# The last feed-forward of a two-layer decoder: two masked variants per token in place of eight adapter experts

## The edit

Each token gets two variants in place of eight. The index of its first and its second best expert is turned into masks over the 128 rank rows (8 experts by 16 ranks): the first mask, and the second less the first. The rank inputs times a mask, in a high and a low part (`am`), are multiplied by the weights `Bg` and `Bu` of all experts at once, in three fp32r products per bank. The six blocks of these weights are loaded once at the start of the program by 16 loads, and split once. The down ranks take three fp32r products over all 128 rank columns and no column groups, one PSUM bank per choice and half; the router's weight, spread over the ranks and zero for all experts but the chosen one, is multiplied in at the end. The products with `Wd`, before between the variants for one half of the tokens, now all stand after the loop. The weights of blocks 0 and 1 are split earlier, ahead of the second convolution layer.

```diff
-EH = NE1 // 2
-VAR = NE1 + 1
+VAR = 1 + TOP1
...
+A_BANKS = (5, 6, 7, 0)
+def lora(k):
+    return k % (2 * VAR) >= 2
+def rank_index(k):
+    return 4 * (k // (2 * VAR)) + k % (2 * VAR) - 2
+def place(j):
+    return 2 * VAR * (j // 4) + j % 4 + 2
...
-            astk = sb_last("astk", [P, 2, NE1, TOK], F32R)
-            bstk = sb_last("bstk", [P, 2, LOW], F32R)
-            adp = sb_last("adp", [P, 2, NE1, 32])
-            with ExitStack() as stacking:
-                ahl = stacking.enter_context(nc.sbuf_tensor("ahl", [P, 2, 2, HALF], F32R))
-                selp = stacking.enter_context(nc.sbuf_tensor("selp", [P, NE1, 2, P], F32R))
-            HF = sb_last("HF", [P, 2, 6, 512])
+            am = sb_last("am", [P, 2, TOP1, 2, TOK], F32R)
+            ahl = sb_last("ahl", [P, 2, 2, TOK], F32R)
...
+            sp.dma_start(bd[:], w_bd).then_inc(bd_in, 16)
+            for e in range(NE1):
+                rows = w_low[:, 0:RANK, :].rearrange("f r (w e c) -> w e r f c", w=2, e=NE1)
+                for w in range(2):
+                    sp.dma_start(lowB[RANK * e:RANK * (e + 1), :, w, :], rows[w, e, :, :, :]).then_inc(lowb_in, 16)
...
+            def split_ffn1(f, slot):
+                pool.wait_ge(ring_in[slot], 8 * (NH + NB0 + f - slot) + 16)
+                pool.wait_ge(ad_in[slot], 8 * (f - slot) + 16)
+                if f >= 2:
+                    pool.wait_ge(f_adp, 4 * (f - 1))
+                else:
+                    pool.wait_ge(u_done, 2 * NB0)
+                pool.tensor_copy(ringh[:, slot, 0:F_RING], ring[:, slot, 0:F_RING]).then_inc(hi_done, 1)
+                pool.wait_ge(hi_done, NH + NB0 + f)
+                pool.tensor_tensor(ringl[:, slot, 0:F_RING], ring[:, slot, 0:F_RING],
+                                   ringh[:, slot, 0:F_RING].bitcast(F32), ALU.subtract).then_inc(w_split, 1)
...
+            pool.wait_ge(lowb_in, 32 * NE1)
+            pool.wait_ge(xt_act, 17)
+            pool.tensor_copy(blh[:], lowB).then_inc(b_hi, 1)
+            pool.wait_ge(b_hi, 1)
+            pool.tensor_tensor(bll[:], lowB, blh[:].bitcast(F32), ALU.subtract).then_inc(b_split, 1)
+            for m in range(TOP1):
+                pool.wait_ge(mask_evac, m + 1)
+                for c in range(2):
+                    half = slice(c * HALF, (c + 1) * HALF)
+                    for w in range(2):
+                        pool.wait_ge(a_lo, 2 * c + w + 1)
+                        pool.tensor_tensor(am[:, w, m, 1, half], ahl[:, w, 1, half].bitcast(F32), maskT[:, m, half],
+                                           ALU.mult).then_inc(am_lo, 1)
+            split_ffn1(2, 0)
+            for q in range(TOP1):
+                pool.wait_ge(picked, q + 1)
+                pool.tensor_copy(wrep[q], (hit1, rest1)[q][:].rearrange("p b e -> p (b e)").unsqueeze(2)
+                                 .broadcast_to([P, B * NE1, RANK])).then_inc(wrep_done, 1)
...
             def high_input(n):
+                c, w = n // 2, n % 2
...
+                act.activation(ahl[:, w, 0, c * HALF:(c + 1) * HALF], bank[:, A_BANKS[n], :], ACT.Copy, scale=SCALING)\
+                    .then_inc(a_hi, 1)
+            def silu1(k):
+                act.wait_ge(gate1_done, k + 1)
+                if k >= 2:
+                    act.wait_ge(f_mul, k - 1)
+                act.activation(SF[:, k % 2, :], bank[:, GATE[k % 2], :], ACT.Silu).then_inc(f_silu, 1)
+            def high_hidden(j):
+                act.wait_ge(f_mul, place(j) + 1)
+                if j >= 4:
+                    act.wait_ge(f_adp, j - 3)
+                act.activation(HSh[:, j % 4, :], HS[:, j % 4, :], ACT.Copy).then_inc(h_hi, 1)
...
+            high_input(2)
+            high_input(3)
+            silu1(0)
+            silu1(1)
+            for m in range(TOP1):
+                act.wait_ge(mask_psum, 2 * m + 2)
+                act.activation(maskT[:, m, :], bank[:, 6 + m, :].bitcast(BF16), ACT.Copy).then_inc(mask_evac, 1)
+            for k in range(2, 2 * VAR * FB):
+                silu1(k)
+                if lora(k - 1):
+                    high_hidden(rank_index(k - 1))
+            high_hidden(4 * FB - 1)
...
+                c, q = 1 - n // 2, n % 2
+                act.wait_ge(wt_psum, n + 1)
+                act.activation(WT[:, q, c * HALF:(c + 1) * HALF], bank[:, q, :], ACT.Copy).then_inc(wt_evac, 1)
...
             def low_input(n):
+                c, w = n // 2, n % 2
...
-                dve.tensor_tensor(ahl[:, n % 2, 1, :], bank[:, n, :], ahl[:, n % 2, 0, :].bitcast(F32),
-                                  ALU.subtract).then_inc(a_lo, 1)
+                half = slice(c * HALF, (c + 1) * HALF)
+                dve.scalar_tensor_tensor(ahl[:, w, 1, half], bank[:, A_BANKS[n], :], SCALING,
+                                         ahl[:, w, 0, half].bitcast(F32), ALU.mult, ALU.subtract).then_inc(a_lo, 1)
...
+            low_input(2)
+            low_input(3)
...
+            for b in range(B):
+                ins = dve.max(top8[:, b, :], we1[:, b, :])
+            link(ins)
+            for b in range(B):
+                ins = dve.max_index(idx8[:, b, :], top8[:, b, :], we1[:, b, :])
+            link(ins)
+            link(dve.tensor_copy(idxf[:], idx8[:]))
+            iota1 = cst[:, C_IOTA:C_IOTA + NE1].unsqueeze(1).broadcast_to([P, B, NE1])
+            iotar = iota1.unsqueeze(3).broadcast_to([P, B, NE1, RANK])
+            def expert_is(q):
+                return idxf[:, :, q:q + 1].broadcast_to([P, B, NE1])
+            for q in range(TOP1):
+                at = expert_is(q).unsqueeze(3).broadcast_to([P, B, NE1, RANK])
+                ins = dve.tensor_tensor(maskrep[:, q, :, :, :], iotar, at, ALU.is_equal)
+                if q == 0:
+                    ins.then_inc(mrep_done, 1)
+            link(ins)
+            dve.wait_ge(mrep_done, 1)
+            dve.tensor_tensor(maskrep[:, 1, :, :, :], maskrep[:, 1, :, :, :], maskrep[:, 0, :, :, :], ALU.subtract)\
+                .then_inc(mrep_done, 1)
+            def hidden(k):
+                f, c = k // (2 * VAR), k % 2
+                if lora(k):
+                    j = rank_index(k)
+                    if j >= 4:
+                        dve.wait_ge(h_lo, j - 3)
+                    h = HS[:, j % 4, :]
+                else:
+                    h = hbase[c][f]
+                dve.wait_ge(f_silu, k + 1)
+                dve.wait_ge(up1_done, k + 1)
+                dve.tensor_tensor(h, bank[:, UP[c], :], SF[:, c, :], ALU.mult).then_inc(f_mul, 1)
+            def low_hidden(j):
+                dve.wait_ge(h_hi, j + 1)
+                dve.tensor_tensor(HSl[:, j % 4, :], HS[:, j % 4, :], HSh[:, j % 4, :].bitcast(F32), ALU.subtract)\
+                    .then_inc(h_lo, 1)
+            def masked_high(m, c):
+                dve.wait_ge(mask_psum, 2 * m + 1)
+                half = slice(c * HALF, (c + 1) * HALF)
+                for w in range(2):
+                    dve.tensor_tensor(am[:, w, m, 0, half], ahl[:, w, 0, half].bitcast(F32),
+                                      bank[:, 4 + m, :].bitcast(BF16)[:, half], ALU.mult).then_inc(am_hi, 1)
+            hidden(0)
+            hidden(1)
+            for m in range(TOP1):
+                for c in range(2):
+                    masked_high(m, c)
+            for k in range(2, 2 * VAR):
+                hidden(k)
+                if lora(k - 1):
+                    low_hidden(rank_index(k - 1))
...
+            for q, into in ((0, hit1), (1, rest1)):
+                link(dve.tensor_tensor(into[:], iota1, expert_is(q), ALU.is_equal))
+                link(dve.tensor_tensor(into[:], into[:], we1[:], ALU.mult))
+                dve.tensor_tensor(into[:], into[:], r1[:].unsqueeze(2).broadcast_to([P, B, NE1]), ALU.mult)\
+                    .then_inc(picked, 1)
+            for k in range(2 * VAR, 2 * VAR * FB):
+                hidden(k)
+                if lora(k - 1):
+                    low_hidden(rank_index(k - 1))
+            low_hidden(4 * FB - 1)
...
-            dve.wait_ge(f_wd, FB)
-            for c in range(2):
-                dve.wait_ge(wt_evac, c + 1)
-                dve.tensor_tensor(HB[:, c, :], bank[:, 6 + c, :], SF[:, c, :], ALU.mult).then_inc(dw_done, 1)
-            norm(5, bd_done, [3, 4, 1, 2], first_bank=2, lead=1)
+            dve.wait_ge(h_lo, 4 * FB)
+            for c in (1, 0):
+                dve.wait_ge(wt_evac, 4 - 2 * c)
+                half = slice(c * HALF, (c + 1) * HALF)
+                for q in range(TOP1):
+                    ins = dve.tensor_tensor(HS[:, 2 * c + q, :], bank[:, 4 + 2 * q + c, :], WT[:, q, half], ALU.mult)
+                link(ins)
+                dve.tensor_tensor(HS[:, 2 * c, :], HS[:, 2 * c, :], HS[:, 2 * c + 1, :], ALU.add).then_inc(dw_done, 1)
+            norm(5, bd_done, [3, 4, 1, 2], first_bank=0, lead=1)
...
+            def logits1(j):
+                pe.wait_ge(xt_act, 18 + 2 * j)
+                for b in range(4 * j, 4 * j + 4):
```

(177 more changed lines are left out.)

191 lines of the change are left out of this document (11 added, 180 removed).

## The computation

```python
# 1,024 tokens, D = 256, DFF = 704, E = 8 experts, K = 2, R = 16, SCALING = 2
gate_base = xf @ Wg.T
up_base = xf @ Wu.T
base_out = silu(gate_base) * up_base @ Wd.T
probs = softmax(xf @ Wr.T)
topw, topi = top_k(probs, K)
expert_w = sum(one_hot(topi, E) * topw[..., None], axis=1)
for e in range(E):
    g_lora = xf @ Ag[e].T @ Bg[e].T * SCALING
    u_lora = xf @ Au[e].T @ Bu[e].T * SCALING
    h = silu(gate_base + g_lora) * (up_base + u_lora)
    acc = acc + h @ Ad[e].T @ Bd[e].T * SCALING * expert_w[:, e:e + 1]
out = layernorm(x + base_out + acc)
```

## The kernel as it stood

| before | |
|---|---|
| time, median of 3 executions | 942.18 us (941.83 to 942.44) |
| profiled execution, its own time | 944.01 us |
| span of its trace | 942.1 us |
| TensorE matmul busy | 872.3 us (93%) |
| VectorE busy | 615.7 us (65%) |
| ScalarE busy | 398.9 us (42%) |
| GpSimd busy | 279.2 us (30%) |
| first product of the last feed-forward (rank inputs) | at 758.0 us |
| first stacking product (selection matrix) | at 769.4 us |
| adapter products (`bd`) | 928.8 to 932.5 us |

### Its profile

One profiled execution on the slowest core, in us unless ns is written; L12 is line 12 of the kernel. 1 busy time (PEld: TensorE's weight loads), 2 busy tenths in 40 slices (PEclk: granted clock), 3 DMA queues, 4 the chain that ended last, 5 costly groups with the idle time before them and its releaser, 6 DMA issues. The chain is left out here.

```text
span 942.1 us, 13581 instructions
## 1 busy us (share of the span) xinstructions
PE 872.3 (93%) x4394; PEld 621.6 (66%) x4394; DVE 615.7 (65%) x1149; ACT 398.9 (42%) x899; POOL 279.2 (30%) x255
## 2 busy tenths in 40 slices
PE   6899999999796899999999799999879699999995
PEld 5788888888343588888888684544534376555554
DVE  4767666676799745445444758888559988555554
ACT  4455555455312323233233415777620046455442
POOL 3122122130297222222220361110068460243300
PEclk9999999999798899999999999999979979999999
DMA  7101101102013011111110300000001014021001
GB/s 287 45 24 45 45 22 45 45 23 62 12 51 100 23 35 51 35 51 51 34 51 17 123 1 1 1 1 1 2 9 47 11 46 151 1 68 50 1 1 45
DMA packets 22321, 40.29 MB, mean 43 GB/s; under 512 B 2592, under 2 KB 13984, under 8 KB 21024
## 3 DMA queue, kind: packets, MB, share of 16 engines
q1 hardware_dynamic: 22272, 39.66, 13.2%
HBM read 38.60 MB, written 1.05 MB: 42 GB/s over the span
## 5 line engine op out<-in xcount | busy, mean ns | idle before, releaser
L1372 PE MATMUL bank<-xTh,ringh 128*128 128x512 f32 x420 | 178.5, 425 | 6.3 <-DVE xTl L1075 3.1
L1374 PE MATMUL bank<-xTh,ringl 128*128 128x512 f32 x420 | 166.9, 397 | 0.0
L1373 PE MATMUL bank<-xTl,ringh 128*128 128x512 f32 x420 | 166.9, 397 | 0.0
L1372 PEld LDWEIGHTS bank<-xTh,ringh 128*128 128x128 f32 x420 | 80.7, 192 | 23.3 <-issue 6.1
L1374 PEld LDWEIGHTS bank<-xTh,ringl 128*128 128x128 f32 x420 | 79.7, 190 | 18.6
L921 ACT ACTIVATE SF<-bank 128x512 f32<-128x512 f32 x108 | 64.5, 598 | 60.9 <-DVE HF L1349 30.6
L1373 PEld LDWEIGHTS bank<-xTl,ringh 128*128 128x128 f32 x420 | 80.1, 191 | 13.8
L1349 DVE TENSOR_TENSOR HF<-bank,SF 128x512 f32<-128x512 f32 x96 | 63.6, 688 | 34.9 <-PE bank L1795 31.0
L834 ACT ACTIVATE arena<-bank 128x512 f32<-128x512 f32 x48 | 28.7, 598 | 126.7 <-PE bank L1374 126.7
L1154 DVE TENSOR_TENSOR arena<-bank,arena 128x512 f32<-128x512 f32 x48 | 33.2, 692 | 64.7 <-PE bank L1582 64.7
L522 POOL CAST ringh<-ring 128x768 fp32r<-128x768 f32 x15 | 12.5, 834 | 153.0 <-DMA ring<-w_attn 135.9
(11 more groups left out here) (231 smaller groups left out, 2042.4 us busy)
## 6 DMA issues: line engine op xcount, KB each, us to landing
ring<-w_moe SPq DMA_DIRECT2D x24, 256.0 KB, 2.7
lowraw<-w_low SPq DMA_DIRECT2D x6, 1024.0 KB, 6.0
ring<-w_attn SPq DMA_DIRECT2D x15, 384.0 KB, 3.1
toep<-toep SPq DMA_DIRECT2D x32, 128.0 KB, 2.1
outring<-w_down SPq DMA_DIRECT2D x24, 128.0 KB, 2.1
outring<-wo_attn SPq DMA_DIRECT2D x16, 128.0 KB, 2.0
ring<-w_ffn SPq DMA_DIRECT2D x6, 256.0 KB, 5.1
wq<-w_attn SPq DMA_DIRECT2D x1, 1344.0 KB, 12.5
```

Of the source, the lines that this page charges most:

```text
L1372: pe.matmul(o, ringh[:, slot, wc], xTh[:, k, halves[j]], start=(k == 0), stop=False)
L1373: pe.matmul(o, ringh[:, slot, wc], xTl[:, k, halves[j]], start=False, stop=False)
L1374: ins = pe.matmul(o, ringl[:, slot, wc], xTh[:, k, halves[j]], start=False, stop=(k == DK - 1))
```

## On the chip

New time over old: 0.9505, so faster.

| | before | after |
|---|---|---|
| time, median | 942.31 us (941.83 to 944.28, 4 runs) | 895.44 us (894.86 to 898.41, 4 runs) |
| ratio, after to before | | 0.9505, 95% interval 0.948 to 0.9531 |
| span of the trace | 942.1 us | 894.2 us |

The account below looks back on a forecast made before the run. TensorE was taken to bound the kernel where the change acts: first block to 786, five blocks 70 us and last down products 2 us, 860 with small waits, 897 with the tail, 898 with early loads; range 889 to 910.

Parts of the forecast that it names:

- TensorE is the limit, and a block will take 14.0 us (60 products of 0.233 us): Hidden loop: 24 base, 24 masked and 12 down products per block, VectorE and ScalarE needing about 7 us each.
- The feared end near 965 us: Strongest way to end slower: waits leave TensorE at half clock, 360 products take 155 us from 768.6; slower got 0.02.
- The stacking stage, 17 us, goes, and some 3 us of mask transposes come back: Ahead of the hidden loop: 17 us of stacking products removed, only 32 small bf16 transposes, about 3 us, return.
- The first block follows GpSimd, about 1.06 us per low part, to 786: First block: masked products follow GpSimd's eight low parts, about 1.06 us each, and end near 786.
- The base products begin at 768.6: Start of the first block: base products run from 768.6 to 774, before the masks are formed.
- The loop ends at 860: Hidden loop's end: 786 + 72 = 858, or 860 with small waits, against 915.6 before: 56 us less.
- small waits: Hidden loop: allowance that moves its forecast end from 858 to 860.
- About 37 us after the loop, some 10 more than before: Tail, 860 to 897: down base 21.1 us, transposes 3, adapter products 3.5, last half's normalization and store about 9.
- Sixteen early loads cost 1 us: Early in the kernel: sixteen small loads, 0.47 us of issue each, may delay the third head by 1 us.

## Review

### Why the prediction was right, and where it missed

The forecast was 898 us, range 889 to 910; measured were 895.44 us. The main cause of the outcome is the number of variants: a token's two variants leave TensorE far fewer products than eight experts did. With that alone changed in the kernel before (two of its experts run, six left out, all else kept), it took 884.47 us in place of 942.61, and its hidden loop 69.8 us in place of 128.4. The changed kernel gets 46.9 us and not that experiment's 58.1. Its blocks (each 128 of the 704 hidden columns) take 13.87 us, against 11.58 us in that experiment and 21.15 us before, because a masked sum needs three products where a stacked one needed one, and the down ranks need twelve where two packed groups did. It saves most of the stacking stage in return, so that stacking, masks and loop together took 90.4 us against 88.3 in the experiment; and the tail is 7.7 us longer than there, because half of the products with `Wd` moved into it.

**TensorE is the limit, and a block will take 14.0 us (60 products of 0.233 us).** Right: 13.87 us, and no idle time of TensorE from 788.33 to 859.91 us. Doing every silu and every VectorE product twice added 3.5 and 3.8 us of work to a block and 0.38 us of time; leaving out 8 of the 60 products took 1.61 us away. The feared end near 965 us, with TensorE at half clock through the loop, did not come: the granted clock was 1.00 from 769.52 to 859.91 us. (Its terms, 768.6, 155 and 37, add up to 961.)

**The stacking stage, 17 us, goes, and some 3 us of mask transposes come back.** The stage took 17.9 us before. Block 0 with its masks now took 18.8 us, 4.9 us over a later block, so 4.9 us came back and not 3: the transposes took 2.2 us, and TensorE was idle for 2.9 us of the block (15.93 us busy of 18.81), waiting for the masks and the low parts. The base products of block 0 hide the rest of the work on the masks.

**The first block follows GpSimd, about 1.06 us per low part, to 786.** The mechanism was right, a size was off: eight low parts took 9.93 us, 1.24 us each. The price had been read from an operation with fp32 inputs; the new one takes a bf16 mask, and whether this makes the difference no run shows. TensorE waited 0.16 to 0.61 us ahead of seven of the eight third products of a masked sum, which take GpSimd's low parts. The last two of them in the timeline:

```profile
784.74 0.39 PE L1801 MATMUL bank<-am,bll 128*128 128x512 f32 x1
785.73 0.50 PE L1804 MATMUL bank<-am,blh 128*128 128x512 f32 x1 [0.61 <-POOL am L703]
786.07 0.39 PE L1800 MATMUL bank<-am,blh 128*128 128x512 f32 x1
786.30 0.40 PE L1801 MATMUL bank<-am,bll 128*128 128x512 f32 x1
787.30 0.50 PE L1804 MATMUL bank<-am,blh 128*128 128x512 f32 x1 [0.60 <-POOL am L703]
```

The masked products ended near 787.6. The later waits of 0.6 us go with two slower low parts: the median was 1.17 us, the slowest 1.61 us.

**The base products begin at 768.6.** They began at 769.5, although this execution had reached the normalization 2.1 us earlier. The step that failed is the tacit one that the way in, from ScalarE's first normalizing operation to the first base product, would stay as it was: it grew from 16.9 to 19.2 us. Of these 2.3 us, TensorE's idle time is 0.3 us (1.46 to 1.79), and its busy time for the same 73 products is 2.0 us (15.43 to 17.38): the clock was at 0.50, 1.2 GHz, for 13.5 us (751.5 to 765.0), and for 6.7 us in the kernel before (753.5 to 760.2). The forecast also left out GpSimd's split of the adapter weights, which ran beside VectorE's last normalizing operations and low parts. TensorE waited 0.85 us for a normalizing operation there; for the low parts, which took 5.73 us for four, it did not wait. With the split begun after them the way took 13.7 us, but with the split in its place it took anything from 16.7 to 19.2 us in five executions, so how much of the growth is the split's stays open.

**The loop ends at 860.** Measured 859.9, but the hit is partly luck: a later start and a slower first block (1.6 us in sum) against 2 us of "small waits" that the loop didn't have. That the start was only 0.9 us late is luck too, as everything ahead had run 2.1 us faster.

**About 37 us after the loop, some 10 more than before.** 34.3 us, 7.8 more: 20.7 us of down base (forecast 21.1), 1.7 us of transposes (3), 3.5 us of adapter products (3.5) and 8.3 us of normalization and store (9). The terms stood as forecast, none of them too small. The down base that left the loop came back here at its full price: the loop is as long as its products, and these were no longer among them.

**Sixteen early loads cost 1 us.** Not confirmed. They take 10.7 us to issue and the third head's weights did come later, but that head was not reached later: in this execution it was 2.5 us further ahead. With the loads moved to a later stage the kernel took 897.15 us (893.68 to 898.50), with the same ratio to the kernel before beside it (0.9501 and 0.9505). How far the third head had come follows the clock of the execution; the size of the term is below the spread, and its sign can't be given. The 16 loads took 0.67 us each to issue, not 0.47.

In sum: -2.1 us to the entry, +2.3 in it, -55.8 in stacking and loop, +7.8 behind, together -47.9 in the span (-46.9 in the medians).

### What to carry to other kernels

Where an engine has no idle time, count its operations in the stage and multiply by the distance between two starts: this gave the new block within 1%, and tells at once that more precise forms (three fp32r products for one sum) eat part of what a smaller algorithm gives. A stage that vanishes may leave part of its latency behind: here the first block's base products covered the work on the masks but for 2.9 us. (Choosing the masks earlier might cover these too; no run tried it.) And where a forecast leaves out a background operation because it will end in time, look at which engine runs beside it.

### What the runs showed of the hardware

VectorE waited for a whole operation of GpSimd and was not merely slowed by a share. In the changed kernel GpSimd's split ran from 755.54 to 759.03 us; of VectorE's four low parts the first, begun beside it, took 3.92 us (755.66 to 759.58), and the other three, begun after it, 1.88 us together. At the start of the kernel before it was the same: GpSimd from 23.35 to 25.55, VectorE's operation from 23.80 to 26.10, 2.30 us in place of 0.68. Both ended 0.55 us after GpSimd's. The Trainium skill ("SBUF — State Buffer", section "SBUF: two separate sides") has the two engines share a pair of ports under an exclusive lock, for VectorE's operations with two SBUF inputs among others, and the one that starts first keeps it for its whole operation; by that rule VectorE waits for the end of GpSimd's operation, which had started first in both cases, and both traces agree. A mean over such a group (5.73 us for four) hides that one operation has waited for all.

Among the kernels with the new code, the spread ahead of the change goes with the pace of TensorE and not with its waits. The six reached the same point at 749.19 to 755.75 us; TensorE's busy time up to there, for the same 3,610 products, went from 697.95 to 705.55 us, its idle time only from 49.9 to 51.3 us. The way from there to block 0 took 16.7 to 19.2 us in five of them with the same code: 18.6 to 19.2 us in four, where the clock averaged 0.64, and 16.7 us in one, where it averaged 0.80. In the two kernels with the old code the idle time differed as well (52.7 and 47.8 us).

Packing in column groups was cheap: a group of four fp32 products of 32 columns by 512 took 0.99 us on TensorE, 0.14 us more than one full-width plain product, which came to 0.85 us (four of them in place of twelve fp32r products made a block 0.64 us longer). Three fp32r products of full width take 0.69 us (3 x 0.231).
